# Attention mask added to the scores on TensorE; maximum and subtraction on VectorE straight from PSUM

**Profile.** How to read it: one execution, slowest core, us unless ns; L and a number is a source line. 1 busy time by engine, 2 the same in 40 slices (tenths; PEclk the granted TensorE clock), 3 DMA queues, 4 the chain that set the end, 5 groups by cost and what they waited for, 6 DMA issues and landing times.

```text
span 294.7 us, 7170 instructions
## 1 busy us (share of the span) xinstructions
PE 269.9 (92%) x3032; PEld 227.3 (77%) x3032; DVE 201.9 (69%) x295; ACT 157.0 (53%) x329; POOL 95.1 (32%) x94
## 2 busy tenths in 40 slices
PE   6999998396869999999999999999999999999995
PEld 6989877274746767898877668989777689988885
DVE  4792156926939998855589997853799975656553
ACT  4538443563375558553754948364565573145540
POOL 1580712254522372240235333422333532040000
PEclk9799689779599999999999999999999999999999
DMA  6362220200200000010120000010000000100002
GB/s 252 89 205 74 73 73 7 73 0 2 71 2 0 2 2 0 3 37 18 28 65 2 0 2 2 0 36 21 20 0 3 2 0 2 53 20 0 0 2 71
DMA packets 6655, 9.70 MB, mean 33 GB/s; under 512 B 992, under 2 KB 5344, under 8 KB 6624
## 3 DMA queue, kind: packets, MB, share of 16 engines
q1 hardware_dynamic: 6336, 8.70, 9.2%
q10 hardware_dynamic: 288, 0.56, 0.5%
HBM read 7.15 MB, written 2.10 MB: 31 GB/s over the span
## 4 chain that ended last, share of the span: by engine, by line
PE 77%; DVE 10%; ACT 5%; issue 5%; DMA 1%; POOL 1%; DVEq 0%; POOLq 0%
PE ps_m L286 27%; PE ps_m L553 12%; PE ps_a L286 10%; PE ps_c L503 5%; PE ps_a L469 4%; DVE h_full L1116 2%; PE ps_a L451 2%; PE ps_c L286 2%; PE ps_c L553 2%; PE ps_a L553 2%; DVE gate L1242 2%; PE ps_c L483 2%; DMA x_in<-x 1%; PE ps_c L492 1%; DVE h_full L1112 1%
## 5 line engine op out<-in xcount | busy, mean ns | idle before, releaser
L286 PE MATMUL ps_m<-h_hi,w_hi 128*128 128x512 f32 x116 | 50.8, 438 | 1.4 <-ACT gate L812 1.3
L818 ACT ACTIVATE g_hi<-gate 128x512 fp32r<-128x512 f32 x32 | 20.3, 633 | 49.3 <-DVE gate L1242 49.3
L286 PE MATMUL ps_m<-h_hi,w_lo 128*128 128x512 f32 x116 | 46.4, 400 | 0.0
L286 PE MATMUL ps_m<-h_lo,w_hi 128*128 128x512 f32 x116 | 46.3, 399 | 0.0
L957 POOL TENSOR_TENSOR g_lo<-gate,g_hi 128x512 fp32r<-128x512 f32 x12 | 15.4, 1284 | 58.1 <-ACT g_hi L818 58.1
L937 POOL TENSOR_TENSOR s_sb<-s_sb,s_max 128x1024 f32<-128x1024 f32 x12 | 22.8, 1904 | 26.6 <-DVE s_max L1185 26.6
L1242 DVE SCALAR_TENSOR_TENSOR gate<-w_raw,gate 128x512 f32<-128x512 f32 x32 | 27.8, 870 | 1.1
L286 PEld LDWEIGHTS ps_m<-h_hi,w_hi 128*128 128x128 f32 x116 | 22.3, 192 | 8.0 <-ACT gate L812 2.7
L553 PE MATMUL ps_m<-w_hi,g_hi 128*128 128x256 f32 x96 | 27.9, 291 | 0.0
L553 PE MATMUL ps_m<-w_lo,g_hi 128*128 128x256 f32 x96 | 27.1, 283 | 0.0
L553 PE MATMUL ps_m<-w_hi,g_lo 128*128 128x256 f32 x96 | 27.1, 282 | 0.0
(11 more groups left out here) (157 smaller groups left out, 657.0 us busy)
## 6 DMA issues: line engine op xcount, KB each, us to landing
w_raw<-weights SPq DMA_DIRECT2D x7, 512.0 KB, 3.5
x_in<-x SPq DMA_DIRECT2D x4, 512.0 KB, 3.7
out<-y SPq DMA_DIRECT2D x16, 128.0 KB, 1.7
s_sb<-mod_w ACTq DMA_DIRECT2D x1, 512.0 KB, 5.1
w_raw<-weights SPq DMA_DIRECT2D x1, 256.0 KB, 6.0
w_pr<-proj_w SPq DMA_DIRECT2D x1, 256.0 KB, 4.4
proj_b<-rows SPq DMA_DIRECT2D x1, 128.0 KB, 6.0
mlp_b<-rows SPq DMA_DIRECT2D x1, 128.0 KB, 4.7
```

What stands on the lines that cost most here:

```text
L286: last = pe.matmul(dst, lhs[a][:, k, lhs_at], rhs[b][:, k, rhs_at], start=(k == 0 and (a, b) == PARTS[0]), stop=(k == n - 1 and (a, b) == ...
L818: act.activation(g_hi[:, j, :], gate[:, j % 2, :], ACT.Copy).then_inc(g_hi_done, 1)
```

**Timings so far.**

- median time of two runs: 297.88 us (297.73 to 298.03)
- the profiled execution: time / span: 296.59 us / 294.7 us
- PE busy: 269.9 us (92%)
- DVE busy: 201.9 us (69%)
- ACT busy: 157.0 us (53%)
- POOL busy: 95.1 us (32%)
- chain that ended last: PE 77%, DVE 10%, ACT 5%, issue 5%
- scores times scale plus mask, DVE, from PSUM, x12: 1.28 us each
- row maximum, DVE, from SBUF, x12: 1.22 us each
- subtraction of the maximum, POOL, x12: 1.90 us each
- exponential, ACT, x12: 1.06 us each
- mask table, PE, once, at 27.91 us: 2.07 us
- span from 84 us to the end, PE granted clock: 1.00 throughout

**Computes.**

```
x = x + attention(adaln(x, c), mask)
x = x + mlp(adaln(x, c))            # silu(h1) * h2

attn = einsum('bhnd,bhmd->bhnm', q, k) * 16 ** -0.5
attn = where(mask == 0, -inf, attn)          # mask: one row of 64 keys per sequence
attn = where(all(attn == -inf), 0, attn)
out  = einsum('bhnm,bhmd->bhnd', softmax(attn), v) @ proj_w.T + proj_b
```

**Modification.** The mask table is gone on TensorE and ACT. DVE builds once two operands, `half_cols` (for each of the four row tiles of 32 partitions, which half of the 128 output rows belongs to a sequence) and `mask_sel` (the mask rows, kept only for the tile's own sequences). For every tile of groups 1 to 3 TensorE opens the accumulation of the scores with four matmuls of these, one in each row tile, 128 output rows by 256 columns, and the score products add to them. DVE takes the maximum straight from PSUM, and then reads PSUM a second time and writes scores less maximum to SBUF. The scale moves into the exponential. POOL no longer takes part. The semaphore on which TensorE waits before it writes the banks again is raised by the subtraction.

```diff
@@ TensorE, scores(g, t)
                 if a > 0:
-                    pe.wait_ge(s_masked, a)
+                    pe.wait_ge(max_subtracted, a)
+                if a == 0:
+                    pe.wait_ge(mask_step, 7)
+                for r in range(ROWS):
+                    pe.matmul(ps_spt[:, 4 * r:4 * r + 4, 0, :], half_cols[row_tile(r)].rearrange("p b q -> p (b q)"),
+                              mask_sel[row_tile(r), TILES * g + t, :].unsqueeze(1).broadcast_to([R, 4, SEQ]),
+                              start=True, stop=False)
...
-                                             start=True, stop=True)
+                                             start=False, stop=(c == CK - 1))
@@ TensorE, p_transposed(g, t)
                 pe.wait_ge(exp_done, a + 1)
-                pe.wait_ge(s_masked, a - t + min(t + 2, TILES))
+                pe.wait_ge(max_subtracted, a - t + min(t + 2, TILES))
@@ TensorE, first_group
                 exp_table()
-                mask_table()
@@ ScalarE
-                act.activation(s_sb[:, t % 2, :], s_sb[:, t % 2, :], ACT.Exp).then_inc(exp_done, 1)
+                act.activation(s_sb[:, t % 2, :], s_sb[:, t % 2, :], ACT.Exp, scale=exp_tab[:, 1, n:n + 1]).then_inc(exp_done, 1)
...
-                mask_copy()
@@ GpSimd, stage_x (also group 0 and stage_y)
-                    if t + 1 < TILES:
-                        subtract_max(g, t + 1)
@@ VectorE
+            def scores_max(g, t):
+
+                n = TILES * g + t
+                a = n - TILES
+                if a > 1:
+                    dve.wait_ge(max_subtracted, a - 1)
+                dve.wait_ge(s_done, a + 1)
+                dve.tensor_reduce(s_max[:, t % 2, :], ps_spt[:, :, 0, :], AX_X, ALU.max).then_inc(max_done, 1)
+
+            def subtract_max(g, t):
...
+                dve.wait_ge(max_done, a + 1)
+                dve.tensor_tensor(heads(s_sb[:, t % 2, :]), ps_spt[:, :, 0, :],
+                                  s_max[:, t % 2, :].unsqueeze(2).broadcast_to([P, HEADS, SEQ]), ALU.subtract)\
+                    .then_inc(max_subtracted, 1)
@@ VectorE, stage_x (the same exchange in group 0 and stage_y, without the add between)
                     if 0 < t < TILES - 1:
-                        scores_masked(g, t + 1)
+                        scores_max(g, t + 1)
                     if t > 0:
                         x1_add(g, t - 1)
                     if 0 < t < TILES - 1:
-                        scores_max(g, t + 1)
+                        subtract_max(g, t + 1)
```

More of the change, by code:

```diff
@@ L90, in block_kernel @@
         exp_tab = sb("exp_tab", [P, 2, NT])
+        tile_of = sb("tile_of", [P, NT])
+        half_of = sb("half_of", [P, BT])
+        half_cols = sb("half_cols", [P, BT, SEQ], F32R)
+        mask_sel = sb("mask_sel", [P, NT, SEQ], F32R)
         x_in = sb("x_in", [P, TILES, C])
@@ L116, in block_kernel @@
         s_sb = sb("s_sb", [P, 2, HEADS * SEQ])
-        mask_add = sb("mask_add", [P, NT, SEQ])
         v_diag = sb("v_diag", [P, TILES, PAIRS, BT, 2, D])
@@ L179, in block_kernel @@
         st_done, first_exp_done = sem("st_done"), sem("first_exp_done")
-        mask_tab_done, mask_tab_copied = sem("mask_tab_done"), sem("mask_tab_copied")
-        s_done, s_masked, max_done = sem("s_done"), sem("s_masked"), sem("max_done")
+        s_done, max_done = sem("s_done"), sem("max_done")
         max_subtracted, exp_done = sem("max_subtracted"), sem("exp_done")
@@ L307, in exp_table @@
             def exp_table():
-                pe.wait_ge(mask_step, 5)
+                pe.wait_ge(mask_step, 6)
                 for b in range(BT):
@@ L316, in exp_table @@
                 last.then_inc(exp_tab_done, 1)
[L318 to L327, removed]
             def x_transposed(g, bank=ps_a):
                 if bank is ps_m:
-                    pe.wait_ge(mask_tab_copied, 2)
+                    pe.wait_ge(v_copied, TILES)
                 elif not is0(g):
@@ L652, in _ @@
             v_proj(0, range(TILES))
-            pe.wait_ge(consts_built, 4)
-            pe.wait_ge(mask_step, 3)
+            pe.wait_ge(consts_built, 5)
+            pe.wait_ge(mask_step, 4)
             first_group()
@@ L744, in first_exps @@
                                bias=exp_tab[:, 0, n:n + 1], scale=exp_tab[:, 1, n:n + 1]).then_inc(first_exp_done, 1)
[L746 to L751, removed]
             def k_copy(g):
@@ L779, in exps @@
             def exps(g, t):
-                act.wait_ge(max_subtracted, TILES * (g - 1) + t + 1)
-                act.activation(s_sb[:, t % 2, :], s_sb[:, t % 2, :], ACT.Exp).then_inc(exp_done, 1)
+                n = TILES * g + t
+                act.wait_ge(max_subtracted, n - TILES + 1)
+                act.activation(s_sb[:, t % 2, :], s_sb[:, t % 2, :], ACT.Exp, scale=exp_tab[:, 1, n:n + 1]).then_inc(exp_done, 1)
             def p_first(g, t):
@@ L932, in x_bias @@
                     pool.tensor_tensor(x_res[:, t, :], x_in[:, t, :], proj_b[:], ALU.add).then_inc(x_biased, 1)
[L934 to L938, removed]
             def x1_power(g, t):
@@ L997, in first_group @@
                 x_bias(1)
-                subtract_max(1, 0)
             def stage_y(g, more):
@@ L1003, in stage_y @@
                     x_bias(g + 1)
-                    subtract_max(g + 1, 0)
             pool.wait_ge(consts_ready, 1)
@@ L1042, in heads_and_rows @@
                 dve.wait_ge(consts_built, 2)
+                dve.tensor_reduce(tile_of[:], row_of[:].rearrange("p (n b) -> p n b", b=BT), AX_X, ALU.add)\
+                    .then_inc(mask_step, 1)
+                dve.tensor_reduce(half_of[:], row_of[:].rearrange("p (n b) -> p b n", b=BT), AX_X, ALU.add)\
+                    .then_inc(heads_ready, 1)
                 dve.tensor_tensor(row_pair[:], row_of[:, 0:BT * CK], row_of[:, BT * CK:2 * BT * CK], ALU.add)\
                     .then_inc(heads_ready, 1)
-                dve.wait_ge(heads_ready, 3)
+                dve.wait_ge(heads_ready, 4)
+                dve.tensor_copy(half_cols[:], half_of[:].unsqueeze(2).broadcast_to([P, BT, SEQ])).then_inc(consts_built, 1)
                 dve.tensor_scalar(sel[:], row_pair[:].rearrange("p (b c) -> p c b", c=CK).unsqueeze(3)
@@ L1057, in masks @@
                 dve.tensor_scalar(mask_is[:], mask_raw[:], 0, None, ALU.is_equal).then_inc(mask_step, 1)
-                dve.wait_ge(mask_step, 1)
+                dve.wait_ge(mask_step, 2)
                 dve.tensor_reduce(all_masked[:], mask_is[:], AX_X, ALU.min).then_inc(mask_step, 1)
                 dve.tensor_scalar(mask_row[:], mask_is[:], MASKED, None, ALU.mult).then_inc(mask_step, 1)
-                dve.wait_ge(mask_step, 3)
+                dve.wait_ge(mask_step, 4)
                 dve.tensor_scalar(seq_scale[:], all_masked[:], -SCALE, SCALE, ALU.mult, ALU.add).then_inc(mask_step, 1)
@@ L1064, in masks @@
                     .then_inc(mask_step, 1)
+                dve.tensor_tensor(mask_sel[:], mask_row[:].bitcast(F32).unsqueeze(1).broadcast_to([P, NT, SEQ]),
+                                  tile_of[:].unsqueeze(2).broadcast_to([P, NT, SEQ]), ALU.mult).then_inc(mask_step, 1)
             def exp_table():
@@ L1165, in _ @@
             heads = lambda ap: ap.rearrange("p (h k) -> p h k", k=SEQ)
-            def scores_masked(g, t):
+            def scores_max(g, t):
+                n = TILES * g + t
+                a = n - TILES
[4 more added lines that the diff above has]
+            def subtract_max(g, t):
                 n = TILES * g + t
@@ L1172, in scores_masked @@
                     dve.wait_ge(pv_done, 3 + a)
-                    dve.wait_ge(mask_tab_copied, 2)
                 else:
                     dve.wait_ge(pt_done, 2 * a - 2)
[L1176 to L1185, removed]
+                dve.wait_ge(max_done, a + 1)
+                dve.tensor_tensor(heads(s_sb[:, t % 2, :]), ps_spt[:, :, 0, :],
+                                  s_max[:, t % 2, :].unsqueeze(2).broadcast_to([P, HEADS, SEQ]), ALU.subtract)\
+                    .then_inc(max_subtracted, 1)
             def p_second(g, t):
@@ L1298, in first_group @@
                 w_split_lo(7)
-                scores_masked(1, 0)
                 scores_max(1, 0)
+                subtract_max(1, 0)
                 adaln2(0, True)
                 h2_second(0)
-                scores_masked(1, 1)
                 scores_max(1, 1)
+                subtract_max(1, 1)
             def stage_y(g, m, more):
@@ L1320, in stage_y @@
                 if more:
-                    scores_masked(g + 1, 0)
                     scores_max(g + 1, 0)
+                    subtract_max(g + 1, 0)
                 y_add(m, 3)
                 if more:
-                    scores_masked(g + 1, 1)
                     scores_max(g + 1, 1)
+                    subtract_max(g + 1, 1)
             heads_and_rows()
```

**Predicted.** The prediction took TensorE as the limit from 84 us on, so that its waits matter. It summed 297.9 + 9.9 + 2 + 1.3 - 0.5 - 0.6 = 310 us, range 304 to 314.

**After the run.** Change in run time: +2.6%.

The change made the kernel slower: 307.79 us in the median (303.86 to 310.05, 11 runs) against 298.51 us before, a ratio of 1.0257 with a 95% interval of [1.0205, 1.0308], or about 7.7 us. The profiled execution, one of the faster ones (304.94 us), has a span of 302.8 us against 294.7.

A forecast was written before the change was run, and what follows sets the result against it.

The forecast's parts named there:

- The direction and the place: Slower by over 2%, chance 0.89, chiefly where TensorE waits to begin the transposes of P, six times in the run.
- the strongest way to the other side: Undisturbed VectorE reaches each maximum about 1.5 us sooner, covering the later release; mask table's 2 us saved; about 297 us (within 2%: 0.08).
- Six times 1.65 us of delay: Ahead of six transposes of P, maximum, residual add and subtraction free the banks 1.65 us later: 9.9 us.
- 1 us at each first tile: At the first tile of the second and third attention group, the gate product can't cover the later release: 2 us together.
- Mask matmuls, 1.3 us in the open: Mask matmuls on TensorE, 0.44 us for similar ones; half the sets fall in waits, the rest add about 1.3 us.
- 0.6 us back from gate products that GpSimd no longer disturbs: Without GpSimd's 1.9 us subtraction, VectorE runs some gate products undisturbed, giving back perhaps 0.6 us.
- 0.5 us back from the mask table: Dropping the mask table gives back about 0.5 us, as the maximum of the first scores ends then anyhow.

**Why the prediction of a slower kernel was right, and where its sum was off.**

The main cause is the later release of the score banks. Before, one read of 1.28 us by VectorE freed the four PSUM banks that the transposes of P (the exponentials of the scores) share with the next tile's scores; after, they were free only when VectorE had taken the maximum and then read PSUM a second time for the subtraction. TensorE, the limiting engine, waited for this: 12.6 us in eight waits instead of 3.7 us in six. With the mask still added on TensorE but a single read put back, the kernel took 298.28 us, ratio 0.9987 [0.9941, 1.0032]. With nothing but the later release put into the kernel before, it took 316.4 us, and 308.65 us when idle products in the waits kept the granted clock at 1.00.

Why the whole bank must wait, although the transposes write the other half of it: the Trainium skill (PSUM — Partial Sum Buffer, PSUM bank collisions raise a hardware error) has it that two engines on one bank and quadrant (32 partitions) at once raise an error, whether or not they touch the same columns. No run here lets them overlap; in the changed kernel the eight transposes that waited began 0.09 to 0.11 us after the end of the last read.

**The direction and the place: right.** The prediction named the six waits ahead of the second and third tiles' transposes, said that they would grow and that two would be added at the first tile of the second and third group. The trace has those eight. What the prediction named as the strongest way to the other side, that VectorE would reach the maximum about 1.5 us sooner, did not happen: in the second group its read began 8.74 and 8.91 us after the preceding transposes before, and 8.69 and 8.76 us after them now.

**Six times 1.65 us of delay: mis-sized.** The stages that end with these waits grew by 1.36 and 1.26 us in the second group, where the clock was full (1.24 to 1.50 in all five such stages at full clock), so about 6 x 1.31 = 7.9 us and not 9.9. What was off was to count the residual add between the two reads with its whole 0.41 us. It delayed the subtraction by 0.15 us: the reads start 1.47 us apart with it and 1.32 without, and with the subtraction moved ahead of the add the waits fell by only 0.8 us.

**1 us at each first tile: nearly.** Those two waits are 1.24 us each.

**Mask matmuls, 1.3 us in the open: about right, though the figure doesn't follow from its row.** Six of the twelve sets at the 0.44 us that the prediction read for a set of this size make 2.6 us. A set takes 0.32 us from its start to the first score product. In the second group the last stage, which holds the sets of the next group's first two tiles, has 0.43 us more of TensorE's busy time (31.96 to 32.39): an estimate of 1.3 us for three groups. The other half of the sets only fills time in which TensorE would wait: with all of them left out, the waits grew to 14.4 us and the kernel took 311.76 us.

**0.6 us back from gate products that GpSimd no longer disturbs: mis-sized.** The stage from the third to the fourth tile's transposes shrank by 0.96, 0.98 and 0.47 us in the three groups (9.49 to 8.53, 9.50 to 8.52, 9.00 to 8.53), 2.4 us in all. In the first of these stages VectorE's gate product took 1.98 us beside GpSimd's subtraction and held up the reciprocal behind it; afterwards it took 0.69. Across the kernels the stage goes with this product: 9.49 and 9.50 us where it took 1.98, 9.00 where it took 1.48 (the third group before), 8.53 where it took 0.69, and 9.65 where, with GpSimd's subtraction put back, it took 2.15.

**The clock: not in the prediction at all.** In the profiled execution the stage from the first to the second tile's transposes of the first attention group took 13.08 us instead of 10.14. Its longer delay explains about 1.36 us; for most of the other 1.6 us the clock does, granted at 0.66 over the five microseconds from 83 us on, at the end of a wait of 2.91 us. Before, TensorE waited 2.81 us there and the clock stayed at 1.00. First the kernel before, then the changed one (PEclk is the last but two):

```profile
85.11 1.09 PE L469 MATMUL ps_a<-ident,s_sb 128*128 128x128 f32 x8 [2.81 <-ACT s_sb L781]
84.00:91.00 7.00, 5.89 (x72) 4.81 (x73) 3.44 (x4) 4.66 (x8) 0.48 (x1) 1.00 0.01 2
```

```profile
83.04 1.09 PE L466 MATMUL ps_a<-ident,s_sb 128*128 128x128 f32 x8 [2.91 <-ACT s_sb L770]
83.00:88.00 5.00, 4.96 (x19) 4.11 (x20) 2.13 (x3) 1.91 (x4) 0.00 (x0) 0.66 0.00 0
```

This fall does not come from the second read. The traces of all four kernels with the mask matmuls show it, 0.66 over five microseconds, also that with a single read, which took 298.28 us; in the four without them the clock stayed at 1.00 there. Why it goes with these matmuls stays open.

**0.5 us back from the mask table: not told apart.** From the first transposes of P to the end, the changed kernel took 219.8 us and the kernel before 209.6. Of the 2.1 us by which the changed kernel reached them sooner (83.04 and 85.11 us) nothing is put down to the change: with the subtraction moved ahead of the add, or with idle products in the later waits, the program is the same up to there, and it reached them at 88.25 and at 85.58 us. What dropping the mask table is worth can't be told from this scatter.

As an estimate, the 10.2 us from those transposes on are 7.9 of delay at six places, 2.5 at the two first tiles, 0.9 of mask matmuls in the open and 1.6 of the clock, less 2.4 that came back with the undisturbed gate products; together 10.5. That the forecast of 310 us lies only 2 us above the median is partly luck. It was too high by 2.0 us for the delay with its add and by 1.8 for the gate products, and too low by 1.6 us for the clock, which it left out, and by 0.5 for the two first tiles.

**What to carry to other kernels.**

When a buffer in PSUM is what the limiting engine waits for, count the time from the first read to the end of the last one that holds it, not the work of the engine that reads. Here a second read from PSUM that saved another engine 1.9 us off the path cost about 1.3 us on it at each of eight places; copying out once and working from SBUF avoided that. Work that the limiting engine did inside such a wait was free here, and taking it out did not shorten the kernel, as the wait grew by as much and the clock fell behind three of the longer waits.

**What the runs showed of the hardware that was not expected.**

- After waits of 1.98 to 2.05 us between stretches of dense products, TensorE's granted clock fell to 0.55 to 0.68 over some 3.4 us all six times in the kernel with nothing but the later release; with the mask matmuls left out of the changed kernel it fell after three of six waits of 1.94 to 2.07 us; after 1.6 to 1.8 us in the changed kernel it stayed at 1.00. So the length of the wait alone does not settle it: at the first tile of the first attention group it fell after 2.91 us in the changed kernel and stayed after 2.81 us in the kernel before. Each of the six falls cost 1.1 to 1.5 us, by the stages with and without idle products in the wait.
- Leaving the 12 sets of mask matmuls out of the changed kernel made it no faster: 311.76 us without, ratio 1.0463 [1.0412, 1.0514], against a ratio of 1.0257 [1.0205, 1.0308] with them; the waits grew from 12.6 to 14.4 us.
- An independent add of 0.42 us on VectorE, placed between an instruction and the one that depends on it, delayed the latter by 0.15 us (starts 1.47 us apart with the add between, 1.32 without).
